# Differential attention layer: variance, normalisation, new row and low part placed a step later on VectorE

**Profile.** The page is one execution under the profiler, slowest core; times in us unless marked ns, Lnnn a source line. Parts: engine busy times, 40 slices in busy tenths (PEclk is TensorE's granted clock), DMA queues, the critical chain, the costliest instruction groups (busy, mean ns, idle before and its releaser), DMA issues. The chain is left out here.

```text
span 2914.7 us, 55727 instructions
## 1 busy us (share of the span) xinstructions
PE 2321.4 (80%) x17758; PEld 2026.2 (70%) x17882; DVE 1959.1 (67%) x5284; ACT 1656.5 (57%) x5876; POOL 934.1 (32%) x1072
## 2 busy tenths in 40 slices
PE   1221699999969998998479983888888879999966
PEld 1010599999957777777359983777777769999844
DVE  3876466666667777777677773887887846555544
ACT  3221477777656555565237763777777745555521
POOL 0524233333323333333245534444444300010010
PEclk9555799999989999999679996999999989999988
DMA  5002200000000000000347762111111010000000
GB/s 220 23 26 66 88 6 4 5 4 5 2 1 1 0 0 0 0 0 0 138 135 249 250 189 76 16 14 16 14 15 16 4 35 6 5 5 5 4 1 29
DMA packets 64763, 122.05 MB, mean 42 GB/s; under 512 B 11085, under 2 KB 51312, under 8 KB 62520
## 3 DMA queue, kind: packets, MB, share of 16 engines
q0 software_dynamic: 23568, 63.85, 8.1%
q1 hardware_dynamic: 41128, 57.40, 5.6%
HBM read 99.65 MB, written 24.18 MB: 42 GB/s over the span
## 5 line engine op out<-in xcount | busy, mean ns | idle before, releaser
L571 ACT ACTIVATE p<-bank,nm 128x128 f32<-128x128 f32 x1280 | 451.4, 384 | 41.7 <-DVE nm L748 41.1
L944 POOL TENSOR_TENSOR work<-work 128x512 f32<-128x512 f32 x128 | 163.5, 1277 | 626.2 <-DVE work L677 626.2
L146 PE MATMUL bank<-weights_b_r,qko_r 128*128 128x256 f32 x1792 | 290.6, 290 | 0.0
L571 ACT ACTIVATION_READ_ACCUMULATOR p<-bank,nm 128x1 f32 x1280 | 286.7, 224 | 0.0
L386 PE MATMUL bank<-ident,p 128*128 128x128 f32 x1280 | 205.1, 284 | 80.9 <-DVE p L763 36.7
L738 DVE TENSOR_REDUCE nmr<-bank 128x4 f32<-128x512 f32 x384 | 250.5, 679 | 10.1 <-PE bank L369 9.3
L471 PE MATMUL bank<-work,weights_a 128*128 128x128 f32 x2048 | 253.4, 277 | 1.2 <-ACT qko L602 0.7
L471 PEld LDWEIGHTS bank<-work,weights_a 128*128 128x128 f32 x2048 | 248.2, 194 | 7.6 <-ACT qko L602 0.9
L146 PEld LDWEIGHTS bank<-weights_b_r,qko_r 128*128 128x128 f32 x1792 | 244.5, 193 | 0.6 <-DVE qko_r L732 0.4
L386 PEld LDWEIGHTS bank<-ident,p 128*128 128x128 f32 x1280 | 143.2, 142 | 136.9 <-DVE p L796 55.7
L359 PE MATMUL bank<-qko 64*128 64x128 f32 (+1 forms) x2560 | 219.5, 286 | 8.4 <-ACT p L571 4.2
(11 more groups left out here) (393 smaller groups left out, 5920.1 us busy)
## 6 DMA issues: line engine op xcount, KB each, us to landing
moe_out<-work SPq DMA_DIRECT2D x47, 256.0 KB, 2.7
weights_b<-l0a_wg_in SPq DMA_DIRECT2D x1, 2304.0 KB, 11.1
X<-x_in SPq DMA_DIRECT2D x1, 2048.0 KB, 18.4
weights_a<-l0x_wq_in SPq DMA_DIRECT2D x1, 2048.0 KB, 11.9
weights_a<-l0x_wo_in SPq DMA_DIRECT2D x2, 1024.0 KB, 18.8
work<-ctxT_in SPq DMA_DIRECT2D x32, 64.0 KB, 1.8
work<-ctx_in SPq DMA_DIRECT2D x32, 64.0 KB, 1.7
weights_b<-l0f_wq_in SPq DMA_DIRECT2D x1, 2048.0 KB, 8.7
```

Source lines behind the costliest of these rows:

```text
L146: mm = nc.tensor.matmul(out, x, y, start=(first and n == 0), stop=(last and n == len(ops) - 1), **kw)
L571: e = nc.scalar.activation(B.p[:, h % 2, a, b * P:(b + 1) * P], PSs[a][:, b * P:(b + 1) * P], ACT.Exp, bias=B.nm[:, j:j + 1], scale=sc, ac ...
L944: nc.gpsimd.tensor_tensor(B.qr[:, :], B.t1[:, :], B.t2[:, :], ALU.add).then_inc(q_roped.sem, 1)
```

**Starting point.**

| what | value |
|---|---|
| median of 3 runs | 2914.45 us (2912.08 to 2916.14) |
| profiled execution, time | 2916.44 us |
| its span | 2914.7 us |
| TensorE (PE) busy | 2321.4 us, 80% |
| VectorE (DVE) busy | 1959.1 us, 67% |
| ScalarE (ACT) busy | 1656.5 us, 57% |
| GpSimd (POOL) busy | 934.1 us, 32% |
| differential layer, 1800 to 2340 us: PE, DVE, ACT, POOL busy | 455.80, 431.57, 395.85, 223.08 us of 540 |
| one of its tiles, 2064.9 to 2099.6 us: PE, DVE, ACT, POOL busy | 29.19, 27.82, 25.68, 15.32 us of 34.7 |

**Reference program.**

```python
q, k, v = x @ Wq, x @ Wk, x @ Wv          # k, v: 4 heads, each used by 4 query heads
q, k = rope(q), rope(k)
s1 = q[..., :64] @ k[..., :64].T / 8      # masked: causal, window of 64
s2 = q[..., 64:] @ k[..., 64:].T / 8
d = relu(softmax(s1) - lam * softmax(s2))
d = d / (sum(d) + 1e-6)
y = concat(d @ v) @ Wo
x = layernorm(x + y)                      # mean, variance + 1e-5, per token
```

**Patch.** On VectorE, in the differential layer: the variance of the layer normalisation goes from the end of step 0 to the start of step 1, the normalisation from step 1 to step 2, the new row's variance from the end of step 1 to the start of step 2, and the low part of the turned input from the end of step 3 to the next tile's step 0, behind the maximum. On GpSimd the new row's reciprocal root (`new_rstd`) goes from step 1 to step 2, keeping the new row (`keep_x`) from step 2 to step 3, and the reciprocal root of the layer normalisation from step 0 to step 1. The last tile keeps the old place for its variance and normalisation.

```diff
--- before.py
+++ after.py
@@ -645,6 +645,11 @@
                 dve.wait_ge(*x_rs(i + 1))
                 nc.vector.tensor_scalar(B.xs[:, :], X[:, i, :], B.xr[:, 0:1], None, ALU.mult).then_inc(x_staged.sem, 1)
 
+            def variance(i):
+                dve.wait_ge(*ln_sq(i - 1))
+                nc.vector.tensor_scalar(B.ve[:, 0:1], B.dev2[:, 0:1], 1.0 / D, LN_EPS, ALU.mult,
+                                        ALU.add).then_inc(ln_var.sem, 1)
+
             def normalise(i):
                 dve.wait_ge(*ln_rstd(i - 1))
                 nc.vector.tensor_scalar(X[:, i - 2, :], B.res[:, :], B.nmean[:, 0:1], B.rstd[:, 0:1],
@@ -727,6 +732,10 @@
                     scale_x(i + 1)
                 if on(0) and g == 1 and L.fetch:
                     new_mean(i + 1)
+                if on(0) and g == 2 and L.fetch:
+                    new_variance(i + 1)
+                if on(5) and g == 1 and diff and not (isinstance(i, int) and i < 2):
+                    variance(i)
                 if on(4) and not diff:
                     dve.wait_ge(*oT_high(s - 3))
                     nc.vector.tensor_tensor(B.oT[1][:, g % 2, :], PO[:, :], B.oT[0][:, g % 2, :].bitcast(F32),
@@ -747,6 +756,8 @@
                     else:
                         nc.vector.tensor_scalar(B.nm[:, 0:4 * subs], B.nmr[:, 0:4 * subs], scale, None,
                                                 ALU.mult).then_inc(nmax.sem, 1)
+                if diff and on(N) and g == 0:
+                    low_xT(i)
                 if on(3) and L.ctx:
                     dve.wait_ge(*pT_high(s - 2))
                     nc.vector.tensor_tensor(B.pT2[1], PPT[:, :], B.pT2[0].bitcast(F32), ALU.subtract).then_inc(pT_ready.sem, 1)
@@ -762,7 +773,7 @@
                     pn = B.p[:, h % 2, 0, :].rearrange("p (b k) -> p b k", b=4)
                     nc.vector.tensor_tensor(pn, pn, B.rs[:, 4:8].unsqueeze(2).broadcast_to([P, 4, P]),
                                             ALU.mult).then_inc(p_ready.sem, 1)
-                if on(5) and g == 1 and L.out == "norm" and not (isinstance(i, int) and i < 2):
+                if on(5) and g == (2 if diff else 1) and L.out == "norm" and not (isinstance(i, int) and i < 2):
                     normalise(i)
                 if on(5) and g == 0 and not diff:
                     residual(i)
@@ -829,19 +840,15 @@
                                                 PK[:, :].rearrange("p (b k) -> p b k", b=4),
                                                 B.rk[:, 0:4].unsqueeze(2).broadcast_to([P, 4, P]),
                                                 ALU.mult).then_inc(k_ready.sem, 1)
-                if on(0) and L.fetch:
-                    if g == 1:
-                        new_variance(i + 1)
-                    if g == 2:
-                        new_x(i + 1)
-                if on(0) and g == N - 1:
+                if on(0) and L.fetch and g == 2:
+                    new_x(i + 1)
+                if on(0) and g == N - 1 and not diff:
                     low_xT(i + 1)
                 split_weights(split_now(i, g, on), g + 2)
                 if on(5) and g == 0 and L.out == "norm":
 
-                    dve.wait_ge(*ln_sq(i - 1))
-                    nc.vector.tensor_scalar(B.ve[:, 0:1], B.dev2[:, 0:1], 1.0 / D, LN_EPS, ALU.mult,
-                                            ALU.add).then_inc(ln_var.sem, 1)
+                    if not diff or (isinstance(i, int) and i == T + 1):
+                        variance(i)
                     if isinstance(i, int) and i == T + 1:
                         normalise(i)
 
@@ -954,11 +961,11 @@
                     fetch_rows(i + 2, g)
                     if g == 0:
                         stage_new(i + 1)
-                    if g == 1:
+                    if g == 2:
                         new_rstd(i + 1)
-                    if g == 2:
+                    if g == 3:
                         keep_x(i + 1)
-                if on(5) and g == 0 and L.out != "keep":
+                if on(5) and L.out != "keep" and (i >= 2 and g == (0 if i == T + 1 else 1) if diff else g == 0):
                     pool.wait_ge(*ln_var(i - 1))
                     nc.gpsimd.tensor_tensor(B.rstd[:, 0:1], B.ve[:, 0:1], chip.mhalf[:, 0:1], ALU.pow).then_inc(ln_rstd.sem, 1)
```

**Estimate beforehand.** The prediction took the differential layer as bound by one loop through VectorE, ScalarE and TensorE. A stall of 1.3 us less about 0.1, over 15 tiles, adds about 18 us: 2932 us, range 2912 to 2946.

**Outcome.** The edit hardly moved the run time (+0.42%).

The changed kernel takes 2927.19 us (median of 6 runs, 2924.90 to 2927.62) against 2914.93 us of the kernel before (6 runs): 12.3 us more, ratio 1.0042, 95% interval 1.0030 to 1.0053, which lies wholly above 1. The profiled execution has a span of 2925.8 us against 2914.7 us, at a mean granted TensorE clock of 0.913 of full speed against 0.912, so a lower clock is not the reason.

A forecast was written before the change was run, and what follows sets the result against it.

The forecast's parts named there:

- Two of the three waits stay: VectorE, differential layer: the variance's and new row's variance's waits (31.3, 27.6 us) remain; only two 0.15 us operations change order.
- The power is ready 1.3 us after VectorE wants it: GpSimd, step 2: new row's power behind the gather, ready 2091.55, wanted 2090.22; 1.3 us stall a tile, little hidden.
- The low part gives up its wait: VectorE, step 0: 1.67 us wait a tile goes, nothing gained; TensorE's projection starts perhaps 0.8 us later, may cost 0.3 us.
- The normalisation only changes its step: VectorE, differential layer: the 0.4 us normalisation merely moves to another step; no cost or gain counted.
- The 18 us: Whole forecast loss in the differential layer: 1.3 us less about 0.1 a tile, over 15 tiles.

**Why the prediction was right, and where its sizes were off.**

The main cause of the 12.3 us is the power of the new row, which the change puts behind a gather of 1.7 us on GpSimd. VectorE then stands still for about 1.30 us in nearly every tile that has a gather, 17.7 us in all. Shown by taking it away: with the power alone put back the kernel takes 2916.30 us, 3.1 us over the kernel before instead of 12.3, so about 9 of the 12.3 us are its. Shown by itself: between two kernels that both have the low part in its old place, the late power makes 17.6 us (2932.83 against 2915.19 us).

*Two of the three waits stay, since the variance and the new row's variance remain ahead of the same maximum.* Right. From the end of step 0 to the start of step 1 VectorE's stream has only `new_mean` between the variance's two places, and it waits for ScalarE too, so only the order of two 0.15 us operations changed: their 33.0 us of waiting became 30.9, and the new row's 27.6 stayed 27.6. The counterproof is the run that puts those operations behind the maximum and its scaling, without the late power and with the low part in its old place: 2886.59 us, 28.6 us less than the same kernel with them ahead of it.

*The power is ready 1.3 us after VectorE wants it, and ScalarE's work hides little.* Right in the size and place of the wait: 1.30 us by the trace. The prediction counted 15 tiles; the trace has 14 such waits, because the last two tiles gather nothing. How much of the stall shows depends on the other move. With the low part in its old place nearly all of it does, 17.6 us in the time beside 17.8 us of waiting. With the low part moved, as in the measured kernel, a tile shows 0.84 us of the 1.30 (35.86 us with the late power, 35.02 with the power back): the stretch from step 2 to 3 is 1.43 us longer, but that from step 3 to 0 is 0.60 us shorter. The Trainium skill, "TensorE: Matmul & The Clock Gate", section "Architectural detail: the array is 16× 32×32, not 1× 128×128", calls GpSimd's queue strictly first in, first out on each of its processors; this trace agrees, since the power has its input at 2092.67 us and begins only at 2099.75, after the gather that began at 2098.59.

*The low part gives up its wait, but the projection, the output product and the residual come later by as much; nothing gained, perhaps 0.3 us a tile lost.* Right where the power is in time: 25.0 us went from in front of the low part and 25.8 us came in front of scores, rotation and residual, and a tile takes 35.02 us with the low part moved against 34.92 us without. Off where the power is late, as in the measured kernel: there the tile is 35.86 us with the low part moved and 36.10 us without. VectorE then comes later to the maximum and finds the scores nearly done (a wait of about 0.4 us a tile instead of 0.75), so moving the low part gives back 0.24 us a tile. The medians say 5.6 us for this (2932.83 against 2927.19 us), taken on two occasions, with intervals of about 3 to 4 us on either side of each ratio.

This is the term that was mis-sized: the prediction took the two moves as separate and let 0.1 us of the stall be hidden, by ScalarE's work. Together they hide 0.46 us of it, about 0.3 us of that in VectorE's wait for the scores.

That the sum came near for a whole tile is in part luck. In the middle of the layer a tile is 1.1 us longer (twelve tiles, from 1876.5 us on before and 1878.8 us after, take 429.8 us against 416.6), where 1.2 was forecast; but it is made up of about 0.84 us of stall, 0.1 us for the low part and 0.2 us for the other moves, which had been put at nothing. The 18 us charged 15 such tiles. By the profile these twelve bring 13.2 us, and the ends of the layer, 2.2 us more ahead of them and 2.0 us less behind, bring almost nothing: from its first scaling of the maximum to its last normalised row the layer takes 583.8 us against 570.4.

*The normalisation only changes its step.* Right: with the power and the low part back in their old places, step 1 to 2 fell from 8.95 to 8.68 us and step 2 to 3 rose from 6.96 to 7.28 us.

Not foreseen was a small cost of the other moves, read below as that of keeping the new row (`keep_x`) in step 3. With the power and the low part back, the tile is still 34.92 us against 34.71, and the time 2915.19 against 2913.17 us, which the interval does not separate from no change.

The forecast of 2932 us was 5 us too high; the range of 2912 to 2946 us held the 2927.19.

**What to carry to other kernels.**

Here a wait in an in-order stream shrank when useful work that does not depend on it came ahead of it (28.6 us less time with the variances behind the maximum); moving an instruction over the border of a loop step, with no such work between the old place and the new, moved nothing (27.6 us before and after). Before an instruction is moved on one engine, look at what its successor on the other engines now stands behind: a result of 0.56 us behind a gather of 1.7 us became the most expensive line of this change. And where a wait falls off one instruction, add up the waits that appear on those behind it: here 25.0 us went and 25.8 came.

**What the runs showed of the hardware that was not expected.**

VectorE's work took longer where a copy on GpSimd ran beside it. The four combinations of the two softmaxes (`p<-p,c`, both inputs in SBUF) take 1.14 us in step 3 before, when GpSimd does no copy there, and 1.44 us in the kernel with power and low part back, where `keep_x` has moved to that step. VectorE before:

```profile
2096.33 1.14 DVE L809 SCALAR_TENSOR_TENSOR p<-p,c 128x128 f32<-128x128 f32 x4
```

VectorE with both put back, the same step:

```profile
2095.83 1.44 DVE L818 SCALAR_TENSOR_TENSOR p<-p,c 128x128 f32<-128x128 f32 x4
```

GpSimd with both put back, at that time:

```profile
2095.73 1.55 POOL L908 DMA_INDIRECT X<-moe_out,slot_row  x1 [0.15 <-issue]
2096.72 0.98 POOL L926 COPY X<-xs 128x256 f32<-128x256 f32 x1
```

Over ten tiles each the means are 1.14 and 1.44 us, with 0 and 0.56 us of the copy's record beside them; step 3 to 0 is longer by the same 0.30 us (9.38 against 9.08). The kernel before shows the same within itself, in step 0, where GpSimd's copy of the next row into `xs` runs beside the four operations:

```profile
2070.80 1.42 DVE L809 SCALAR_TENSOR_TENSOR p<-p,c 128x128 f32<-128x128 f32 x4
```

```profile
2070.66 1.55 POOL L903 DMA_INDIRECT X<-moe_out,slot_row  x1
2071.64 0.99 POOL L913 COPY xs<-X 128x256 f32<-128x256 f32 x1
```

The gather alone does not do it there: in steps 1 to 3 it lies beside the four operations for about 0.9 to 1.1 us, and they take 1.14 us. The overlap of the records does not give the size, though: in the kernel with the low part alone put back the operations of step 3 take 1.37 us beside only 0.12 us of the copy's record. There step 3 to 0 is 9.10 us, so the lengthening does not always reach the time. No run moved the copy alone, so this is read, not isolated. The Trainium skill, "SBUF — State Buffer", section "Who interferes with whom", states that a VectorE instruction with two SBUF inputs contends with a GpSimd instruction that reads SBUF, and that the order of issue decides which of the two is held up; the longer VectorE time agrees with the contention, and no run here shows the order.
